# A graph network kernel: VectorE's add of the sums and copy of the Q rows ahead of the block operands

## The diff under test

In VectorE's turn the block operands are moved from ahead of add(q) and q_window(q + 2) to behind them. What each of them computes, their buffers and their waits stay as they are, and no other engine's list is touched.

```diff
@@ -1094,11 +1094,11 @@
                     bias_h0(0)
                 if q == 80:
                     bias_x(B_BE)
-                if 0 <= q + 1 - LAG < STEPS:
-                    block_operands(q + 1 - LAG)
                 add(q)
                 if q + 2 < NQ:
                     q_window(q + 2)
+                if 0 <= q + 1 - LAG < STEPS:
+                    block_operands(q + 1 - LAG)
```

## The program it belongs to

```
h = relu(layernorm(x))
# layer 0: one message per edge, summed by destination
msg_in = concat([h[src], h[dst], edge_attr])
msgs   = relu(msg_in @ mW1 + mb1) @ mW2 + mb2
agg    = segment_sum(msgs, dst) / max(count, 1)
upd    = relu(concat([h, agg]) @ uW1 + ub1) @ uW2 + ub2 + h
x      = x + layernorm(upd) * gamma + beta
# layer 1: x += h @ W1 + b1 + segment_sum(h[src], dst) @ W2 + b2
# layer 2: x += segment_sum(norm * (h @ W)[src], dst) + bias
# layer 3: x += h + relu(0.9 * segment_sum(norm * h[src], dst) + 0.1 * h)
```

## Where the time went without the edit

| | before |
|---|---|
| time, median of 3 | 1211.76 us (1209.23 to 1212.58) |
| the profiled execution's own time | 1207.87 us |
| its span in the profile | 1206.0 us |
| TensorE busy | 940.5 us (78%) |
| VectorE busy | 619.5 us (51%) |
| ScalarE busy | 345.8 us (29%) |
| GpSimd busy | 471.9 us (39%) |

### Its profile

How to read it: one execution, slowest core, us unless ns; L and a number is a source line. 1 busy time by engine, 2 the same in 40 slices (tenths; PEclk the granted TensorE clock), 3 DMA queues, 4 the chain that set the end, 5 groups by cost and what they waited for, 6 DMA issues and landing times.

```text
span 1206.0 us, 21175 instructions
## 1 busy us (share of the span) xinstructions
PE 940.5 (78%) x8131; PEld 773.3 (64%) x8131; DVE 619.5 (51%) x1791; ACT 345.8 (29%) x794; POOL 471.9 (39%) x476
## 2 busy tenths in 40 slices
PE   3224777777777777777877779949999899999997
PEld 2124777677777777777777778634546688885444
DVE  6233586867677677667686668583101300014201
ACT  3201233333333333333333334471001100016400
POOL 4375556566565666566666661034000000003000
PEclk9666999999999999999999999979999799999999
DMA  6721355645554555775555554812426487767441
GB/s 181 185 55 49 90 165 157 173 142 165 146 165 142 169 165 161 151 277 158 148 166 160 155 168 159 312 65 105 165 86 243 164 297 277 280 219 261 171 159 30
DMA packets 115933, 201.52 MB, mean 167 GB/s; under 512 B 17108, under 2 KB 81751, under 8 KB 115572
## 3 DMA queue, kind: packets, MB, share of 16 engines
q1 hardware_dynamic: 96196, 169.16, 42.7%
q0 software_dynamic: 13872, 28.32, 9.4%
q10 hardware_dynamic: 5760, 2.62, 0.9%
HBM read 131.37 MB, written 68.69 MB: 166 GB/s over the span
## 4 chain that ended last, share of the span: by engine, by line
PE 40%; DVE 22%; another core or an unknown queue 16%; issue 10%; ACT 7%; DMA 2%; SPq 1%; POOL 1%; ACTq 0%; DVEq 0%; POOLq 0%
PE ps L1472 14%; PE ps L1468 11%; DVE room L1011 6%; DVE room L986 4%; DVE room L1004 3%; PE ps L1337 3%; PE ps L1338 2%; DVE room L993 2%; PE ps L1452 2%; PE ps L1347 2%; PE ps L1367 2%; ACT h L670 1%; ACT room L718 1%; DVE room L980 1%
## 5 line engine op out<-in xcount | busy, mean ns | idle before, releaser
L559 POOL DMA_INDIRECT room<-p_rows,idx x416 | 415.9, 1000 | 255.1 <-PE ps L1338 149.3
L1337 PE MATMUL ps<-room,ident 128*128 128x128 f32 x832 | 177.8, 297 | 175.0 <-DVE room L980 80.1
L1337 PEld LDWEIGHTS ps<-room,ident 128*128 128x128 f32 x832 | 134.3, 203 | 187.8 <-issue 187.8
L712 ACT ACTIVATE room<-ps 128x400 bf16<-128x400 f32 x200 | 102.5, 512 | 370.5 <-remote 356.0
L1472 PE MATMUL ps<-room,pair 128*128 128x512 bf16 (+1 forms) x1050 | 206.4, 358 | 0.6 <-POOL pair L586 0.5
L1367 PE MATMUL ps<-room 128*128 128x100 bf16 x2400 | 180.8, 208 | 16.8 <-issue 16.7
L1338 PE MATMUL ps<-room 128*128 128x128 f32 x832 | 170.6, 289 | 0.0
L1367 PEld LDWEIGHTS ps<-room 128*128 128x128 bf16 x2400 | 149.6, 98 | 30.8 <-issue 28.1
L1472 PEld LDWEIGHTS ps<-room,pair 128*128 128x128 bf16 x1050 | 96.7, 98 | 106.3 <-POOL pair L586 2.0
L1365 PE MATMUL ps<-room 128*128 128x100 bf16 x800 | 154.3, 209 | 10.8 <-issue 10.8
L1011 DVE TENSOR_TENSOR room<-room,Wp 128x800 bf16<-128x800 bf16 x300 | 156.2, 574 | 0.0
(11 more groups left out here) (175 smaller groups left out, 882.6 us busy)
## 6 DMA issues: line engine op xcount, KB each, us to landing
weight_blocks<-room SPq DMA_DIRECT2D x100, 400.0 KB
room<-count_blocks SPq DMA_DIRECT2D x12, 3200.0 KB, 11.4
room<-weight_blocks SPq DMA_DIRECT2D x12, 3200.0 KB, 10.9
count_blocks<-room SPq DMA_DIRECT2D x100, 200.0 KB
room<-dst_row SPq DMA_DIRECT2D x104, 128.0 KB
room<-p_rows,idx POOLq DMA_INDIRECT x416
edge_windows<-room SPq DMA_DIRECT2D x1, 3328.0 KB
pair<-degrees SPq DMA_DIRECT2D x2, 1600.0 KB
```

Of the source, the lines that this page charges most:

```text
L559: return pool.indirect_dma_start(to, None, table, bass.IndirectOffsetOnAxis(ap=at, axis=0))
L712: act.activation(cnt_out[:, u % OUTS, :, at16].rearrange("p h (b w) -> p b h w", w=4), of, ACT.Copy)\
L1337: pe.matmul(to, ident[:, :], G[:, n % GS, c, :], start=True, stop=False)
```

## Expected

The prediction took the message stage's loop through copy, operands, blocks, sums and window as the bound. Losing 0.2 to 0.25 us a turn, some 20 us, plus 4 us in the last turns gave 1236 us, range 1195 to 1272 us.

## Measured

Change in run time: +0.92%.

| | before | after |
|---|---|---|
| time, median of 18 | 1212.17 us | 1226.64 us |
| ratio of the times | | 1.0092 (95% interval 1.0064 to 1.0120) |
| the profiled execution's own time | 1207.87 us | 1222.58 us |
| its span | 1206.0 us | 1220.8 us |
| last add of the stage starts at | 757.8 us | 772.1 us |

The changed kernel is slower by 0.9%. The medians count all 18 executions, while the ratio leaves out six slow ones of the changed kernel: by the ratio the change costs some 11 us (8 to 15), by the medians 14.5. A turn is taken here from the start of one add (L973) to the start of the next. The whole difference lies in the message stage: it ends 14.3 us later, and what follows takes 448 to 449 us in both. Of the 14.3 us, 6.0 fall in the last six turns and 8.3 in the turns before them.

The account below looks back on a forecast made before the run.

Parts of the forecast that it names:

- Which way it would go: Whole kernel: slower by over 0.3% at chance 0.64, within 0.3% at 0.12, faster by over 0.3% at 0.24.
- The last turns: End of the message stage, where no gathers run: loop 5.7 us against a turn of 4.3, costing 4 us in all.
- the handover from the operands to TensorE: Message stage, between VectorE's operands and TensorE's blocks: put at 0.25 us of the new loop.
- The turns with gathers: Message stage while gathers run: 0.2 to 0.25 us lost a turn, some 20 us; 48 us if the full 0.5 were lost.
- the new loop: Message stage: copy's end, operands, handover, half the blocks, sums, window, handover, add and copy; 6.75 us with gathers, against 6.25.
- the late handover: From the window's recorded end to VectorE's add while gathers run: 1.26 us in one case, about 0.2 us without gathers.
- a case in which the gathers hold the turn at 6.25 us and only the last turns lose: Message stage: gathers, not VectorE's order, set the turn; time about 1216 us, no chance of its own given.
- Its way to a faster kernel: Message stage: handover 0.2 us with gathers too, loop 5.7 us, 95 turns give 50 us back: 1162 us; faster 0.24.

## Afterwards

### Why the kernel became slower, and why by less than forecast

**The main cause.** Ahead of the add, VectorE's operands for a step of the blocks were ready a turn before TensorE needed them. Behind the copy of the Q rows they are ready 3.2 us after the add starts, and TensorE needs them in that same turn, before its sums and before the next window that the add waits for. So they are in the loop that closes each turn. Where no gathers run, this makes the turn 5.33 us instead of 4.71, and the very last one 5.26 instead of 2.42. With the gathers left out after the first six quads the changed order was 41 us slower than the old one (1112.2 against 1071.5 us, one execution each), and with two gathers a quad instead of four 59 us (1174.1 against 1115.6). With all gathers and the new order in the last seven quads alone the kernel took some 7 us more than before (ratio 1.0060, 1.0027 to 1.0093), of the 11 us (ratio 1.0092, 1.0064 to 1.0120) that the full change cost.

**Which way it would go: right.** The forecast said that the operands enter the loop, that little can be won by the earlier copy, and that the kernel becomes slower. The trace shows VectorE's idle time moved from ahead of the operands (121.6 us in 200 to 700 us) to ahead of the add (147.1 us), and TensorE's blocks now waiting for the operands.

**The last turns: right in kind.** The forecast gave the loop 5.7 us, against an old turn of 4.3, and the last turns 4 us in all. Measured were 5.33 against 4.71 us a turn and 6.0 us in all, of which 2.8 lie in the very last turn, which the forecast didn't single out; that 4 and 6.0 are so near is partly luck. The loop came out too long because its parts were added from start to end of each record, where VectorE's next operation starts some 0.1 us before the record of the last one ends, and because the handover from the operands to TensorE, put at 0.25 us, was 0.05.

**The turns with gathers: the step that failed.** The forecast took the turn before as 6.25 us and the new loop as 6.75, and charged about half of the 0.5 us between them, "0.2 to 0.25 us a turn, some 20 us", on the guess that a wait for operands absorbs part of the late handover. Measured were 0.03 us in the median turn (6.29 to 6.32) and 0.07 to 0.09 in the mean, 8.3 us between the profiled executions; by the ratios of the full change and of the last seven quads alone it was 4 us, which isn't clear of noise. The 6.75 us was too long in two terms. From the add to TensorE's first block it had 3.58 us (0.48 + 2.85 + 0.25), where 3.21 was measured. The other is the late signal of TensorE: 1.26 us from window to add had been read from one turn and put on top of all else. With the window's own 0.22 that makes 1.48 us from the window's start, where the changed kernel shows a median of 1.09 us (mean 1.28). Between the two, from the first block to the window, 1.70 us was forecast and 1.94 measured.

Above all, the old turn already held such a delay in another place. In 66 of 78 turns VectorE waited, mostly 1.8 to 1.9 us, ahead of its first operand for the signal of blocks whose last matmul had been recorded as ended 3.9 us before, in the turn looked at; the trace called the releaser "remote", and the forecast used that idle time only to say that the add wasn't waiting. The mean of that wait, 1.56 us a turn (121.6 us in 78 turns), is about what separates the old turn of 6.29 us from the 4.72 us without gathers. The change took that wait away and put another in its place. Both orders are stretched by gathers, from 4.72 to 6.29 us the old one and from 5.33 to 6.32 us the new one, and at four gathers a quad nearly the same turn comes out. With two gathers the turns are 5.20 and 5.94 us, and the old order's wait ahead of the operands is gone (0.1 us in 72 turns), so the meeting at four isn't a general softening of the cost.

**The other cases of the forecast.** It also named a case in which the gathers hold the turn at 6.25 us and only the last turns lose, at about 1216 us. For the turns with gathers that comes nearer to the traces than the 0.2 to 0.25 us that it settled on. Its way to a faster kernel was that the window was really ready about 1 us before the add, so that the loop would be 5.7 us with gathers too. The first half may well be so in the old order; but moved to where the window now falls, its signal is late by 0.7 us (1.09 us from window to add in the median turn, 0.43 without gathers), and the kernel didn't become faster.

**What stays open.** That the gathers make TensorE's signals late, by the records, is shown: without them every such wait is short and the median turn is 4.72 us, with all stores and loads in place. How they do it isn't: whether by GpSimd's making of the descriptors, by the data that they move or by their own semaphore updates was not separated, nor whether the late signal or TensorE's being held up comes first. TensorE made 66 pauses in 200 to 700 us of the kernel before, inside the blocks, each ending just before a late signal's work began, and none with two gathers or without. That four gathers, issued 1.25 us apart, and the signal behind them pace the turn at 6.3 us in both orders fits the rows, and so do the changed kernel's pairs of a turn of 7.0 and one of 5.5 us, but no run fixed it. A gather also took 1.074 us in the changed kernel against 0.999 before, and how much of the 8 us comes from that wasn't tried.

**A tempting repair, tried.** With the operands behind the copy but built one step ahead, the last turns were back at 4.71 us, and the kernel took 1258.4 us (ratio 1.0386). The two operand buffers then make VectorE wait, each turn, for the signal of blocks just issued: 2.0 us with gathers, 0.23 without.

### What to carry to other kernels

When an operation is moved within one engine's list, ask who uses its result and how many turns later: work that was ready a turn ahead becomes part of the loop when it slips behind the operation that closes the turn, and its cost then is its full length less what else filled the turn. A wait whose releaser the profile doesn't find must be named from the code, by its semaphore, before a sum is made; here that wait was 1.6 us of each old turn, as much as lies between 6.3 us with gathers and 4.7 without. A stage may have two reasons to be slow that hide each other, so a price read in its last turns, where one of them has ended, isn't the price in the others.

### What the runs showed of the hardware

TensorE's signals can come long after its matmuls, by the profile's records, while GpSimd issues indirect DMAs. In the changed order, from the start of the window's matmuls to the add that waits for them, the median was 0.43 us with no gathers, 1.03 us with two a quad and 1.09 us with four. The granted clock was 1.00 of full speed from 400 to 500 us with four gathers, in both orders, and turns there are as long as elsewhere, so it isn't the clock. In the kernel before, TensorE also paused inside its blocks, 66 times in 200 to 700 us, and each pause ended less than 0.1 us before ScalarE or VectorE started on what a late signal had released; with two gathers a quad or none there was no such pause. In the old order the whole turn went from 4.72 to 5.20 and 6.29 us with none, two and four gathers.

The Trainium skill, "SBUF — State Buffer", section "A bandwidth-pool intuition that's wrong (but worth ruling out)", says that two operations slow each other through a structural stall and not by sharing bandwidth, and has such a stall between VectorE and the descriptors that GpSimd makes. The traces here agree in so far as the traffic as a whole isn't the reason: late signals appear only where gathers run, while without gathers the DMA engines moved 144 to 185 GB/s (each 100 us from 200 to 600), against 157 to 192 in the kernel before, with some 600 KB of stores a turn, and the median turn was 4.72 us. Whether it is a stall of that kind, and which part stalls TensorE's signals, no run here shows.
